# Recurrent sums of a GRU in units of 128 columns, in another order

## The edit

The recurrent sums are cut into units of 128 columns: r of both parts in one bank (two banks in turn), z and n of each part in a bank of its own (one bank per part, seeded again each step). A step does r with pieces 0 and 1, part 0's z and n with 0 and 1, and behind part 1's state part 0's z and n with 2, r with 2 and 3, part 0's z and n with 3, then all of part 1's z and n. VectorE transposes part 1's r between part 0's two scans; ScalarE copies three seeds of 128 columns in a step. b_hn goes into the seeds through the same rows as the other biases. The projections of r and z are two shares of 128 columns in each block of 16 steps; none is made ahead but block 0's. The zeroing of the banks, the first table load and the last group's context multiplies (now on GpSimd) are placed otherwise.

```diff
+def rz_shares(block):
+    return [("r", block, 0), ("z", block, 0)]
+FIRST_SHARES = rz_shares(0) + [("n", 0, m) for m in range(KF)]
...
+        G = Group(LAST)
+        pool.wait_ge(raw_copied, LAST + 1)
+        wait(pool, final_done, 2 * G.batch)
+        for q in range(KT):
+            at = times(q)
+            pool.wait_ge(inv_made, LAST + 1 + q)
+            pool.tensor_tensor(context[G.half][:, at], raw[:, at], inv_sum[:, at], ALU.mult).then_inc(context_made, 1)
...
-    sums = [ps(f"sums_{i}", (P, PARTS, 512)) for i in range(2)]
+    r_sums = [ps(f"r_sums_{i}") for i in range(2)]
+    zn_sums = [ps(f"zn_sums_{p}") for p in range(PARTS)]
...
-            act.activation(sums[t % 2][:, :, 0:SUMS], seeds[n % 2][:, at, :, :], ACT.Copy).then_inc(seeded, 1)
+        def seed_r(t):
+            act.activation(r_sums[t % 2][:, 0:PAIR], seeds_of(t)[:, 0:PAIR], ACT.Copy).then_inc(r_seeded, 1)
+
+        def seed_zn(t, p):
+            act.activation(zn_sums[p][:, 0:PAIR], seeds_of(t)[:, PAIR * (p + 1):PAIR * (p + 2)],
+                           ACT.Copy).then_inc(zn_seeded[p], 1)
...
         for t in range(D):
+            gate(0, t)
+            update(0, t)
+            gate(1, t)
+            if t + 1 < D:
+                seed_zn(t + 1, 0)
+            update(1, t)
+            if t + 1 < D:
+                seed_zn(t + 1, 1)
             if t + 2 < D:
-                seed(t + 2)
+                seed_r(t + 2)
...
-            for p in range(PARTS):
-                step(t, p)
+            dve.wait_ge(r_done, t + 1)
+            turn_r(t, 0)
+            turn_n_and_z(t, 0)
+            scan_n(t, 0)
+            turn_r(t, 1)
+            scan_state(t, 0)
+            turn_n_and_z(t, 1)
+            scan_n(t, 1)
+            scan_state(t, 1)
...
-        def recur(t, p, k):
+        def recur(bank, at, t, k):
             for j in range(KF):
-                mm = pe.matmul(sums[t % 2][DK * j:DK * j + B, p, 0:SUMS], states[:, t, k // PC, :, k % PC, 2],
-                               whh[:, k, j, p, :], start=False, stop=(k == KF - 1), skip_group_check=True)
+                mm = pe.matmul(bank[DK * j:DK * j + B, 0:PAIR], states[:, t, k // PC, :, k % PC, 2],
+                               whh[:, k, j, at:at + PAIR], start=False, stop=(k == KF - 1), skip_group_check=True)
...
         for t in range(D):
             wait(pe, state_made[0], t)
-            recur(t, 0, 0)
-            recur(t, 0, 1)
-            recur(t, 1, 0)
+            pe.wait_ge(r_seeded, t + 1)
+            r_of_both(t, 0)
+            r_of_both(t, 1)
+            pe.wait_ge(zn_seeded[0], t + 1)
+            zn(t, 0, 0)
+            zn(t, 0, 1)
             wait(pe, state_made[1], t)
-            recur(t, 0, 2)
-            recur(t, 0, 3)
-            recur(t, 1, 1)
-            recur(t, 1, 2)
-            recur(t, 1, 3)
+            zn(t, 0, 2)
+            r_of_both(t, 2)
+            r_of_both(t, 3).then_inc(r_done, 1)
+            zn(t, 0, 3).then_inc(zn_done[0], 1)
+            pe.wait_ge(zn_seeded[1], t + 1)
+            for k in range(KF - 1):
+                zn(t, 1, k)
+            zn(t, 1, KF - 1).then_inc(zn_done[1], 1)
```

More of the change, by code:

```diff
@@ L57 @@
 SUMS = GATES * PC * DK
-RZ_PART = 2 * PC * DK
+GATE = PC * DK
+PAIR = 2 * GATE
+ROW = PARTS * SUMS
 RZ = 2 * T
@@ L64 @@
 LOADS = [range(0, 3), range(3, 6), range(6, 8)]
[L70 to L78, removed]
+def rz_shares(block):
+    return [("r", block, 0), ("z", block, 0)]
+FIRST_SHARES = rz_shares(0) + [("n", 0, m) for m in range(KF)]
+SHARES, FILL_AT = list(FIRST_SHARES), {}
 for n in range(1, BLOCKS):
     chunk, m = (n - 1) // KF + 1, (n - 1) % KF
-    SHARES += rz_shares(n, (WHOLE, HALVES)) + [("n", chunk, m, CB)] if chunk < CHUNKS else rz_shares(n, (HALVES, HALVES))
-AHEAD = len(FIRST_SHARES) + 1
-FILL_AT = dict(enumerate((i, f) for i in range(AHEAD, len(SHARES)) for f in range(KF)))
+    for at, share in enumerate(rz_shares(n) + ([("n", chunk, m)] if chunk < CHUNKS else [])):
+        for f in range(KF):
+            FILL_AT[BLOCK * (n - 1) + KF * at + f] = (len(SHARES), f)
+        SHARES.append(share)
 EVACUATE_AT = {t + 1: i for t, (i, f) in FILL_AT.items() if f == KF - 1}
-BIAS_AT = {t + 1: SHARES[i][1] for t, i in EVACUATE_AT.items()
-           if SHARES[i][0] == "rz" and SHARES[i][2] + SHARES[i][3] == PARTS * RZ_PART}
+BIAS_AT = {t + 1: SHARES[i][1] for t, i in EVACUATE_AT.items() if SHARES[i][0] == "z"}
 def shares_until(kind, n):
@@ L407, in divide @@
                 dve.reciprocal(inv_sum[:, at], psum_p[:, at]).then_inc(inv_made, 1)
-                if q == 0:
+                if G.n < LAST:
                     dve.wait_ge(raw_copied, G.n + 1)
                     wait(dve, final_done, 2 * G.batch)
-                dve.wait_ge(inv_made, G.n + 1 + q)
-                dve.tensor_tensor(context[G.half][:, at], raw[:, at], inv_sum[:, at], ALU.mult).then_inc(context_made, 1)
+                    dve.wait_ge(inv_made, G.n + 1)
+                    dve.tensor_tensor(context[G.half][:, at], raw[:, at], inv_sum[:, at], ALU.mult).then_inc(context_made, 1)
         for G in stages:
@@ L601, in __init__ @@
         self.wih = sb("wih", [P, KF, GATES * T])
-        self.whh = sb("whh", [P, KF, KF, PARTS, SUMS])
+        self.whh = sb("whh", [P, KF, KF, ROW])
         h0 = sb("h0", [P, PARTS, B, PC])
         bias_n = sb("bias_n", [P, KF])
[L605 to L612, removed]
+        biases = sb("biases", [P, 2, ROW])
+        zeros = sb("zeros", [P, PAIR], BF16)
+        seeds = sb("even_seeds", [P, BLOCK, ROW])
+        self.tiles = h0, bias_n, biases, zeros, seeds
         self.loaded, self.zeroed = (ctx.enter_context(nc.semaphore(n)) for n in ("gru_loaded", "gru_zeroed"))
-        self.loads = 2 * KF + 3 + KF
+        self.loads = 2 * KF + 3
     def load_weights(self, sp, io, tiles):
@@ L620, in load_weights @@
             out, name = ((self.wih, "wih"), (self.whh, "whh"))[which]
-            flat = out[:, k, :] if which == 0 else out[:, k, :, :, :].rearrange("p j h n -> p (j h n)")
+            flat = out[:, k, :] if which == 0 else out[:, k, :, :].rearrange("p j n -> p (j n)")
             sp.dma_start(flat, io[name][P * k:P * k + P, :]).then_inc(self.loaded, 16)
     def load(self, sp, io):
-        h0, bias_n, biases_rz, _, _, seed_n = self.tiles
-        for tile, name in ((biases_rz[:, :, :], "b_rz"), (bias_n[:, :], "b_in"), (h0[:, :, :, :], "h0")):
+        h0, bias_n, biases, _, _ = self.tiles
+        for tile, name in ((biases[:, :, :], "b_rows"), (bias_n[:, :], "b_in"), (h0[:, :, :, :], "h0")):
             sp.dma_start(tile, io[name]).then_inc(self.loaded, 16)
[L629 to L633, removed]
     def zero(self, pool):
-        _, _, _, zeros, seeds, seed_n = self.tiles
-        pool.memset(seed_n[:, :, :], 0.0).then_inc(self.zeroed, 1)
-        pool.memset(seeds[:, :, :, :], 0.0).then_inc(self.zeroed, 1)
+        _, _, _, zeros, seeds = self.tiles
+        pool.memset(seeds[:, :, :], 0.0).then_inc(self.zeroed, 1)
         pool.memset(zeros[:, :], 0.0).then_inc(self.zeroed, 1)
@@ L661, in each @@
         return [sem(f"{name}_{p}") for p in range(PARTS)]
[L663 to L666, removed]
+    h0, bias_n, biases, zeros, even_seeds = pre.tiles
+    seeds = [even_seeds, sb("odd_seeds", [P, BLOCK, ROW])]
+    bias = sb("bias", [P, ROW])
+    gi_rows = sb("gi_rows", [P, ROW])
+    seed_rows = sb("seed_rows", [P, ROW])
     states = sb("states", [P, D + 1, PARTS, B, PC, 3])
@@ L728, in spread @@
             for b in range(B):
-                sp.dma_start(seeds[n % 2][b:P:DK, :, :, 0:RZ_PART],
-                             rz_rows[b:P:B, :]).then_inc(seed_in, 16)
+                sp.dma_start(seeds[n % 2][b:P:DK, :, :], seed_rows[b:P:B, :]).then_inc(seed_in, 16)
         def store_y(c):
@@ L753, in add_bias @@
         def add_bias(n):
-            pool.wait_ge(gi_made, shares_until("rz", n))
+            pool.wait_ge(gi_made, shares_until("z", n))
             if n == 0:
                 pool.wait_ge(bias_made, 1)
-            pool.tensor_tensor(rz_rows[:, :], rz_rows[:, :], bias_rz[:, :], ALU.add).then_inc(biased, 1)
+            wait(pool, seed_in, 16 * B * n)
+            pool.tensor_tensor(seed_rows[:, :], gi_rows[:, :], bias[:, :], ALU.add).then_inc(biased, 1)
         add_bias(0)
@@ L781, in evacuate, with seeds_of @@
         def evacuate(i):
-            kind, n, at, width = SHARES[i]
+            kind, n, m = SHARES[i]
             act.wait_ge(gi_summed, i + 1)
-            if kind == "rz":
-                act.activation(rz_rows[:, at:at + width], gi_sum[i % 2][:, 0:width], ACT.Copy).then_inc(gi_made, 1)
-            else:
[L788 to L792, removed]
+            if kind == "r":
+                wait(act, biased, n)
+                act.activation(gi_rows[:, 0:PAIR], gi_sum[i % 2][:, 0:PAIR], ACT.Copy).then_inc(gi_made, 1)
+            elif kind == "z":
+                act.activation(gi_rows[:, PAIR:ROW].rearrange("p (h n) -> p h n", h=PARTS)[:, :, 0:GATE],
```

(103 more changed lines are left out.)

20 lines of the change are left out of this document (9 added, 11 removed).

## The computation

```python
x = x + attention(x, cond_2048, Wq, Wo)          # (16, 256, 512)
def cell(h, x):                                  # 256 steps, h is (16, 512)
    gi = x @ W_ih + b_ih
    gh = h @ W_hh + b_hh
    i_r, i_z, i_n = jnp.split(gi, 3, axis=-1)
    h_r, h_z, h_n = jnp.split(gh, 3, axis=-1)
    r = jax.nn.sigmoid(i_r + h_r)
    z = jax.nn.sigmoid(i_z + h_z)
    n = jnp.tanh(i_n + r * h_n)
    return (1.0 - z) * n + z * h
x = x + scan(cell, cond_2048, x)
```

## Baseline

| | us |
|---|---|
| median of 3 runs | 934.79 (933.77 to 934.83) |
| the profiled execution | 933.47 |
| its span (slowest core; all 927.4 to 931.7) | 931.7 |
| TensorE busy | 876.2 (94%) |
| VectorE busy | 497.7 (53%) |
| ScalarE busy | 434.5 (47%) |
| recurrent sums on TensorE (L915), busy | 720.4 |
| share of L915 in the chain that ended last | 59% |

### One profiled run, no edit

One profiled execution on the slowest core, in us unless ns is written; L12 is line 12 of the kernel. 1 busy time (PEld: TensorE's weight loads), 2 busy tenths in 40 slices (PEclk: granted clock), 3 DMA queues, 4 the chain that ended last, 5 costly groups with the idle time before them and its releaser, 6 DMA issues.

```text
span 931.7 us, 42703 instructions; the slowest of 8 cores (927.4 to 931.7 us)
## 1 busy us (share of the span) xinstructions
PE 876.2 (94%) x18591; PEld 491.7 (53%) x18598; DVE 497.7 (53%) x2669; ACT 434.5 (47%) x1945; POOL 195.3 (21%) x611
## 2 busy tenths in 40 slices
PE   7698989999999999999999999999999999999997
PEld 2232365555555555555555555555555555555543
DVE  3667455555555555555555555555555555555554
ACT  1244534444444444444444444544444444444443
POOL 3587831111111121111111111111111211111111
PEclk7799999999999999999999999999999999999999
DMA  7785200000000000000000000000000000000000
GB/s 127 124 191 151 103 8 4 8 3 9 3 9 4 9 3 20 4 9 4 9 3 5 6 4 20 5 9 3 9 3 9 3 4 20 3 9 4 9 2 13
DMA packets 15919, 22.01 MB, mean 24 GB/s; under 512 B 1866, under 2 KB 12786, under 8 KB 15732
## 3 DMA queue, kind: packets, MB, share of 16 engines
q1 hardware_dynamic: 15732, 19.29, 9.2%
HBM read 9.78 MB, written 1.05 MB: 12 GB/s over the span
## 4 chain that ended last, share of the span: by engine, by line
PE 63%; DVE 13%; ACT 7%; issue 2%; DVEq 0%; ACTq 0%
PE sums L915 59%; DVE turned L854 5%; ACT z_triples L822 4%; DVE states L867 4%; DVE n_pairs L854 3%; ACT h_triples L825 3%; PE gi_sum L896 3%; DVE turned_z L854 2%; PE gi_sum L891 1%; PE y_turned L908 0%; ACT L810 0%; ACT y_rows L804 0%; ACT n_pairs L788 0%; ACT sums L799 0%; DVE y L717 0%
## 5 line engine op out<-in xcount | busy, mean ns | idle before, releaser
L915 PE MATMUL sums<-whh,states 128*2 128x192 f32 x16384 | 720.4, 326 | 28.3 <-DVE states L867 17.4
L915 PEld LDWEIGHTS sums<-whh,states 128*2 128x2 f32 x16384 | 383.7, 85 | 310.8 <-DVE states L867 128.4
L820 ACT ACTIVATE r_pairs<-turned 128x4 f32<-128x4 f32 x512 | 89.7, 175 | 372.7 <-DVE turned L854 372.7
L854 DVE STREAM_TRANSPOSE turned<-sums 128x64 f32<-128x64 f32 x512 | 130.8, 255 | 247.7 <-PE sums L915 247.7
L765 POOL COPY h_triples<-states 128x4 f32<-128x4 f32 x512 | 102.8, 201 | 674.3 <-DVE states L867 674.3
L867 DVE TENSOR_TENSOR_SCAN states<-z_triples,h_triples 128x12 f32<-128x12 f32 x512 | 93.3, 182 | 125.2 <-ACT h_triples L825 125.2
L854 DVE STREAM_TRANSPOSE n_pairs<-sums 128x64 f32<-128x64 f32 x512 | 134.0, 262 | 0.0
L822 ACT ACTIVATE z_triples<-turned_z 128x4 f32<-128x4 f32 x512 | 106.3, 208 | 36.9
L854 DVE STREAM_TRANSPOSE turned_z<-sums 128x64 f32<-128x64 f32 x512 | 106.0, 207 | 0.0
L863 DVE TENSOR_TENSOR_SCAN turned<-r_pairs,n_pairs 128x8 f32<-128x8 f32 x512 | 93.6, 183 | 0.0
L825 ACT ACTIVATE h_triples<-turned 128x8 f32<-128x8 f32 x512 | 91.2, 178 | 0.0
(11 more groups left out here) (81 smaller groups left out, 266.5 us busy)
## 6 DMA issues: line engine op xcount, KB each, us to landing
wih<-in_wih SPq DMA_DIRECT2D x4, 768.0 KB
whh<-in_whh SPq DMA_DIRECT2D x4, 768.0 KB
keys<-q_hi SPq DMA_DIRECT2D x12, 128.0 KB, 3.6
qrys<-q_hi SPq DMA_DIRECT2D x12, 128.0 KB, 3.6
x_proj<-in_x SPq DMA_DIRECT2D x4, 256.0 KB, 3.9
keys<-q_mid SPq DMA_DIRECT2D x8, 128.0 KB, 4.4
qrys<-q_mid SPq DMA_DIRECT2D x8, 128.0 KB, 4.7
x_res<-in_x SPq DMA_DIRECT2D x2, 512.0 KB, 7.2
```

Source lines behind the costliest of these rows:

```text
L820: act.activation(r_pairs[p][:, :, :, 1], turned_r[p][:, 0:B, :], ACT.Sigmoid).then_inc(pairs_made[p], 1)
L854: return dve.transpose(out, sums[t % 2][:, p, gate * PC * DK:gate * PC * DK + PC * DK])
L915: mm = pe.matmul(sums[t % 2][DK * j:DK * j + B, p, 0:SUMS], states[:, t, k // PC, :, k % PC, 2], whh[:, k, j, p, :], start=False, stop=(k ...
```

## A guess before measuring

The prediction took the recurrence's loop of dependencies, 256 steps of 3.08 us, as the bound: 0.07 x 256 = 18 us saved there and about 1.2 ahead of it, in all 20 us, to 915 us, range 906 to 929.

## Measured

The edit saved 0.85% of the run time.

The kernel after took 926.44 us (median) against 934.28 for the kernel before on the same chip: a ratio of 0.9915 (95% interval 0.990 to 0.9929), 8 us where 20 were forecast. One of the four runs of the kernel after took 1035.41 us, with one die at a granted clock of 0.82, and is left out of the ratio.

The account below looks back on a forecast made before the run.

Parts of the forecast that it names:

- The forecast of 3.01 us: Recurrence step: loop of dependencies through part 1's state, 0.98, 0.88, 0.23 to TensorE and 0.92, down from 3.08 us.
- One of the two reasons given for 0.98 instead of 0.93: First transpose to part 0's state scan: n comes one unit later, and part 1's r transpose is put in.
- The row it was read from: Profile row of eight projection units of 128 columns in 1.95 us, from which about 0.22 a unit was taken.
- The three seed copies: ScalarE in a step: three seeds of some 0.28 us for one of 0.49, staying in its gaps.
- 0.7 was forecast: Ahead of the recurrence: last context piece, at 123.22, could be some 0.7 us earlier, reciprocals no longer waiting behind VectorE's multiplies.
- TensorE's work, 2.61 and 0.22, fits in: Recurrence step: TensorE's sums, 2.61 us, and a projection unit, 0.22, fit within the loop of 3.01 us.
- its rival that short units do not keep their pace: Recurrent sums: 96 loads at 35 ns are 3.37 us, step over 3.3, time near 1005 us; chance of slower 0.09.
- the opening, forecast 1.2 us shorter: Ahead of the recurrence: earlier reciprocals, and a projection share, bank opening and table load off the way, about 1.2 us.

## Afterwards

### Why the prediction came out at two fifths of its gain

**The main cause.** The quiet step fell from 3.08 to 3.00 us, because part 1's r is transposed between part 0's two scans and no longer stands between the two parts. Put back behind the first scan, it made the step 3.155 us and the kernel 951.3. So the earlier r is worth some 0.155 us in a step, and the rest of the change costs 0.07 of it. Over 255 steps the shorter loop is worth 21 us. On the slowest core some 14 of them were given back within the recurrence, in steps that TensorE fills (8) and in stalls of its instruction supply (6), and 2 more were lost ahead of it.

**Right: the loop.** The forecast of 3.01 us, from 0.98 to part 0's scan, 0.88 to part 1's and 1.15 back, measured 0.98, 0.88 and 1.14. One of the two reasons given for 0.98 instead of 0.93 was not needed: with r transposed behind the scan it was 0.98 all the same, which leaves the n sums that come a unit later. A unit of 128 columns does run at 0.22 us, as forecast (two units, 16 weight loads, in 0.43 to 0.44). The row it was read from gives 0.24 by plain division, eight units in 1.95 us, since it holds the end of the last matmul; 0.22 came without that step being said. The three seed copies stayed in ScalarE's gaps. The context multiplies on GpSimd gained 0.84 us where 0.7 was forecast.

**Wrong: "TensorE's work, 2.61 and 0.22, fits in".** That took every fill (the projection work that TensorE does between the sums of two steps) for a piece of r or z. A piece of the n projection, 128 x 128 on the full array, holds TensorE for 0.42 us (505.39 to 505.81), and 2.62 us of sums, 0.42, and 0.11 until the next sums flow make 3.15. A shorter loop can't shorten such a step: before it took 3.13. The 48 of them are 7.3 us over the quiet step on the quickest core, where they were 2 to 2.5 over it before. With three of four such pieces left out, the steps that lost them fell to between 3.00 and 3.04, and the kernel took 922.6 us. The 12 steps that transpose a piece of y take 3.21 us, 0.21 over the quiet step (before: 0.01), 2.5 us in all. They took 3.21 with the longer loop of 3.155 too, so here as well it is TensorE's work that sets them. The trace of before showed it: ahead of the n piece, whose own load is of 128 columns, the loads stood idle for 0.33 us at 508.09, while the pieces for r and z joined the sums without a gap. First the piece in the kernel before, then eight in a row in the kernel after:

```profile
508.09 0.30 PEld L896 LDWEIGHTS gi_sum<-xT,wih 128*128 128x128 f32 x2 [0.33 <-issue]
...
124.45 1.86 PEld L926 LDWEIGHTS gi_sum<-xT,wih 128*128 128x128 f32 x16 [0.20 <-issue]
```

The Trainium skill, "TensorEngine Tiling (Array Packing)", Key Properties, says that changing the tiling mode drains TensorE; this trace agrees: eight full-array pieces in a row took 1.86 us, 0.23 each, and a single one between quadrant sums 0.42. No run here parts such a drain from a load of 128 columns that nothing hides.

**Missed: TensorE's instructions ran short.** The prediction costed columns and loads, and its rival that short units do not keep their pace was about the speed of single loads. Neither asked how many instructions per microsecond TensorE can be given. The sums of a step went from 128 to 192 of them. Long steps came up in which TensorE waited for no engine and no semaphore, and several pairs of such stalls lay 256 instructions apart. They took 0.4 to 5.8 us, by core, in the steps of the sums and r and z alone, and since the slowest core sets the time, its share counts. With the same columns in 112 instructions a step there were none on any core, and the kernel took 915.4 us (some 5 of those 11 us come from a slightly shorter step, 2.98 to 2.99 for the quiet one, and not from this). The kernel before, with its matmuls cut in two and 256 instructions a step, went from 934 to 1139 us, at 69 instructions of TensorE per us, with a stall at almost every 256th and a packet of the instruction queue in every 3.7 us. Its first two steps still took 3.09 us on six of the eight cores, 87 instructions per us, so it is the supply that ran short and not the pace at which TensorE can take instructions. The kernel after needs 64 per us in a quiet step and 69 in one with a piece of r or z (208 in 3.00 us). So the supply had a limit of 68 to 70 per us in these long straight programs, and the kernel after works close under it, where its lead over the engine runs out now and then. The Trainium skill, "Runtime: NRT & Kernel Launch", Instruction fetch mechanics, says that each engine's instructions are refilled over its own DMA queue in blocks of 256 (16 KiB), at a cost that is mostly hidden. The blocks are in the trace (205 packets of 16.4 KB for 52,428 instructions); that the cost is hidden doesn't hold for TensorE here, and the measurement decides. What makes one core lose 0.4 us and another 5.8 was not settled; on the core that lost 5.8, 26% of these packets took over 1.3 us between 200 and 900 us, on the other seven 9 to 16%.

**Wrong: the opening, forecast 1.2 us shorter, was 2.2 longer.** Moving the zeroing of the banks, the table load and a projection share off the way was taken as a gain in full. But the next thing to wait for was the transfer of the seeds, which now carries all 384 columns and was waited for until 4.2 us behind its last issue (127.23 to 131.48), while before the seeds were copied 3.3 us behind that (129.78 to 133.06). In the DMA packets of the slowest cores the transfer runs from 127.22 to 130.44, 3.2 us, and before from 129.76 to 131.94, 2.2 us. The queue's lines, after (127 to 131 us) and before (129.5 to 132.5):

```profile
q1 hardware_dynamic: 136, 0.20, 22.1%
...
q1 hardware_dynamic: 264, 0.13, 19.7%
```

The copy came 1.04 us behind the last packet after and 1.12 before. So in the kernel before, too, the seeds came hardly earlier than the copy that used them: with their transfer ending where it did, taking the table load, the zeroing and a share off the way could gain only about 0.1 us (an estimate from these two gaps). The longer transfer is most of the 1.1 us by which TensorE started later behind the last copy of xT (10.47 and 9.38 us); GpSimd's bias add over 384 columns, 1.00 us instead of 0.72 over 256, adds to it. The rest of the 2.2 us is the clock: TensorE stood idle for 3.0 us, its granted clock fell to 0.55, and on most cores the first step's sums took up to 1.4 us longer than at the full clock and the following step up to 1.0. With idle matmuls in that gap all eight cores had the full clock and the first transpose 1.85 us after TensorE's start. That removed the clock's part, 1.2 us of the 3.06 on the slowest core, not the seeds' wait.

**The sum.** In 255 steps, on the slowest cores profiled: 21.7 us from the quiet step (3.085 to 3.00), less 5.6 for the steps with an n projection (8.1 over the quiet step instead of 2.5), 2.5 for y, 0.4 for step 0 and 5.8 for the irregular ones, which leaves the 7.5 measured to 0.1. With the opening's +2.2 and the multiplies' -0.8, and 2 us by which the earlier part of that core happened to be quicker, that is the 7.9 us between the spans. The range given, 906 to 929, held the time of 926.44; the size of the gain, 20, did not hold.

### What to carry to other kernels

Take the length of a step for each kind of step, with what the busiest engine does in that kind, and not once for the loop: a loop that gets shorter stops at the kinds that fill the engine. Count the instructions of an engine per microsecond beside their work, above all before cutting matmuls into shorter ones; in a long unrolled program TensorE got no more than about 70 per us here. When something is taken off the front of a chain, look for what was ready only just behind it, and whether the idle time that opens costs the clock.

### What the runs showed of the hardware that was not expected

- TensorE's instructions, matmuls and weight loads together, came at 68 to 70 per us at most over hundreds of microseconds, in packets of 256, one in 3.7 us though each took only some 1.1 us itself. At 65 per us there were irregular stalls of 0.2 to 0.75 us, at 63 hardly any, at 46 and 40 none.
- The shortage isn't felt at once: with 256 instructions a step the first two steps still ran at 3.09 us on six of the eight cores, and only then did the steps go to 3.9.
- A full-array float32 matmul of 128 columns costs 0.23 us in a row of its like and 0.42 between matmuls on quadrants.
- 3.0 us without work at the start of the recurrence lowered the granted clock to 0.55 over the next 3.1 us on the core shown; one of the eight cores kept the full clock behind a pause as long.
